# One gathered tile of eight replaced by one-hot masks and matmuls over a table in SBUF (graph network, message rounds)

**Profiler page.** One profiled execution on the slowest core, in us unless ns is written; L12 is line 12 of the kernel. 1 busy time (PEld: TensorE's weight loads), 2 busy tenths in 40 slices (PEclk: granted clock), 3 DMA queues, 4 the chain that ended last, 5 costly groups with the idle time before them and its releaser, 6 DMA issues.

```text
span 9983.5 us, 134249 instructions
## 1 busy us (share of the span) xinstructions
PE 4455.4 (45%) x35424; PEld 3082.9 (31%) x35425; DVE 4159.8 (42%) x7125; ACT 2405.8 (24%) x3541; POOL 7408.3 (74%) x7827
## 2 busy tenths in 40 slices
PE   5666666656666666566666662222221221111111
PEld 3444444444444444344444441111111111111111
DVE  4444444444444444444444443333333333333333
ACT  2222222222222222222222221222211222222222
POOL 6777777767777777677777776777777767777776
PEclk8666666666666666676766775555555555555555
DMA  2111111111111111111111111111111111111111
GB/s 61 34 34 34 34 33 34 34 32 34 34 34 34 34 34 34 32 41 40 41 40 33 41 39 30 34 34 34 34 32 29 33 32 28 28 28 28 28 27 27
DMA packets 520951, 339.21 MB, mean 34 GB/s; under 512 B 305797, under 2 KB 382758, under 8 KB 520726
## 3 DMA queue, kind: packets, MB, share of 16 engines
q0 software_dynamic: 250080, 256.58, 13.6%
q1 hardware_dynamic: 231160, 49.72, 2.4%
q10 hardware_dynamic: 39648, 32.12, 1.0%
HBM read 301.68 MB, written 32.11 MB: 33 GB/s over the span
## 4 chain that ended last, share of the span: by engine, by line
POOL 68%; issue 25%; PE 3%; DVE 1%; ACT 1%; POOLq 1%; DMA 0%; DVEq 0%; ACTq 0%; SPq 0%
POOL gath L425 68%; PE pre L622 0%; PE sums L630 0%; POOLq L422 0%; PE pre L638 0%; DVE hot L809 0%; PE hotT_ps L615 0%; PE pre L740 0%; DMA gath<-msg_table,idx 0%; DVEq L317 0%; PE x_sums L682 0%; POOLq L313 0%; POOLq L432 0%; ACT rel_buffer L555 0%; PE pre L689 0%
## 5 line engine op out<-in xcount | busy, mean ns | idle before, releaser
L425 POOL DMA_INDIRECT gath<-msg_table,idx x4689 | 4446.6, 948 | 1524.7 <-issue 1520.8
L425 POOL DMA_INDIRECT gath<-rel_table,idx x3126 | 2959.1, 947 | 1030.1 <-issue 1029.8
L630 PE MATMUL sums<-m,hot 128*128 128x192 bf16 x7840 | 1388.4, 355 | 2240.3 <-DVE m L1068 2227.0
L630 PEld LDWEIGHTS sums<-m,hot 128*128 128x128 bf16 x7840 | 1044.3, 142 | 2410.1 <-DVE m L1068 2300.5
L809 DVE TENSOR_TENSOR hot<-col_ps,dst_rel 128x1024 bf16<-128x1024 f32 x980 | 1194.6, 1219 | 655.1 <-PE sums L630 519.3
L864 DVE TENSOR_TENSOR pre<-pre,gath 128x512 f32<-128x512 f32 x588 | 411.5, 700 | 1888.7 <-SPq L365 1692.1
L469 ACT ACTIVATE m<-pre 128x512 bf16<-128x512 f32 x588 | 351.1, 597 | 3249.4 <-DVE pre L864 3230.8
L622 PE MATMUL pre<-a,hotT 128*128 x14112 | 843.9, 228 | 535.2 <-ACT hotT L457 535.1
L638 PE MATMUL pre<-w_e_diag,attr 128*128 (+1 forms) x1176 | 954.3, 905 | 211.4 <-issue 185.5
L615 PE MATMUL hotT_ps<-ident_b,hot 128*128 128x128 bf16 x4704 | 481.5, 263 | 1126.3 <-DVE hot L809 1124.9
L622 PEld LDWEIGHTS pre<-a,hotT 128*128 128x128 bf16 x14112 | 739.0, 121 | 651.5 <-issue 626.5
(11 more groups left out here) (125 smaller groups left out, 3455.1 us busy)
## 6 DMA issues: line engine op xcount, KB each, us to landing
gath<-msg_table,idx POOLq DMA_INDIRECT x4689
gath<-rel_table,idx POOLq DMA_INDIRECT x3126, 2.4
attr<-in_edge_attr SPq DMA_DIRECT2D x588, 64.0 KB
rel_table<-rel_buffer ACTq DMA_DIRECT2D x98, 256.0 KB
idx<-src_sb SPq DMA_DIRECT2D x588, 4.0 KB
idx<-rel_sb SPq DMA_DIRECT2D x392, 4.0 KB, 1.7
msg_table<-b_rows ACTq DMA_DIRECT2D x21, 224.0 KB, 2.5
xaT<-in_xT SPq DMA_DIRECT2D x1, 1568.0 KB
```

Source lines behind the costliest of these rows:

```text
L425: pool.indirect_dma_start(gath[:, b * TILES + u, :], None, table, bass.IndirectOffsetOnAxis(ap=idx[b][:, u:u + 1], axis=0)).then_inc(S["ga ...
L630: last = nc.tensor.matmul(to[:, 0:3 * D], hots[:, u, :], parts[:, u, :], start=u == 0, stop=u == TILES - 1)
```

**Timings so far.**

| | before |
|---|---|
| time, median of three runs | 9965.48 us (9963.98 to 9975.13) |
| profiled execution, its own time | 9985.34 us |
| span of its trace | 9983.5 us |
| GpSimd busy | 7408.3 us (74%) |
| TensorE busy | 4455.4 us (45%) |
| VectorE busy | 4159.8 us (42%) |
| ScalarE busy | 2405.8 us (24%) |
| share of the chain that ended last | GpSimd 68%, issue 25%, TensorE 3% |
| granted TensorE clock, message rounds (3000 to 5000 us) | 0.68 of full speed |
| granted TensorE clock, relational rounds (7000 to 9000 us) | 0.51 of full speed |
| VectorE's one-hot matrix of 1,024 columns (L809), all rounds | x980, 1219 ns each |
| sums of a further window (L630, x_sums), eight matmuls each | x1920, so 240 in 980 chunk passes |

**Reference program.**

```python
for l in range(3):                                   # message rounds
    m_in = concatenate([x[dst], x[src], edge_attr], axis=1)
    m = relu(m_in @ msg_w[l] + msg_b[l])
    agg = segment_sum(m, dst, num_segments=n)
    x = relu(concatenate([x, agg], axis=1) @ upd_w[l] + upd_b[l])
x = layernorm(x0 + x)
for bases, coef, wself, bias in layers:              # relational rounds (two)
    W = einsum('rb,bio->rio', coef, bases)
    msgs = einsum('ni,rio->rno', h, W)[etype, src]
    h = segment_sum(msgs, dst) + h @ wself + bias
out = layernorm(x + h)
```

**Modification.** In the message rounds GpSimd gathers seven tiles of a chunk. For the eighth, the table's source parts `b_rows` are split before each round into three bf16 parts, `b3`, kept in SBUF. A node number is split into a row of a window, a window modulo 4 and a block of four windows. VectorE builds a mask (`build_mask`) that holds for each of the 13 blocks and each edge a one-hot column over the 128 rows; TensorE multiplies it with the four windows of each block and the three parts (`find`: 39 matmuls of up to 256 columns), adding up in the PSUM tile `found`; VectorE then chooses one window of the four (`pick`) and writes the rows into `gath`. The edges' row numbers come for each chunk by a DMA that spreads 128 numbers over all partitions. `sums` has one PSUM buffer instead of two, and `squares` shares the memory of `a_rest`.

```diff
+FETCHED = TILES - 1
+CANDIDATES = 4
+    STEPS_HI = -(-NW // CANDIDATES)
...
+        b3 = sb("b3", [P, 3, NW, D], BF16)
...
+        row = [sb(f"row{q}", [P, P], F32) for q in range(2)]
+        mask = [sb(f"mask{q}", [P, STEPS_HI, P], BF16) for q in range(2)]
+        picked = sb("picked", [P, CANDIDATES, D], F32)
...
-        sums = [pb(f"sums{q}", [P, TILES * D]) for q in range(2)]
+        sums = pb("sums", [P, TILES * D])
+        found = pb("found", [P, TILES * D])
-        col_ps = pb("col_ps", [P, P])
+        col_ps = pb("col_ps", [P, P + STEPS_HI])
...
+            def load_row(c, n, q):
+                sp.wait_ge(mask_built, n - 1)
+                sp.dma_start(row[q][:, :], row_dram[ds(c, 1), :].to_broadcast([P, P])).then_inc(row_loaded[q], 16)
...
                         if S is M:
                             load_attributes(c + 2, rnd * NCH + c + 2, b % 2)
+                            load_row(c + 3, rnd * NCH + c + 3, (b + 1) % 2)
...
                     for b in range(BUFFERS):
-                        gather(M, msg_table[l % 2], l, i, b, "z_done")
+                        gather(M, msg_table[l % 2], l, i, b, "z_done", FETCHED)
...
+            def split_rows(l):                       # ScalarE
+                act.wait_ge(msg_stored, 16 * NG * (l + 1))
+                act.wait_ge(found_done, NCH * l + 1)
+                with act.Fori(0, NG) as j:
+                    group = b_rows[:, ds(j * GROUP, GROUP), :]
+                    act.activation(b3[:, 0, ds(j * GROUP, GROUP), :], group, ACT.Copy).then_inc(split_hi, 1)
+                    act.wait_ge(split_rest, NG * l + j + 1)
+                    act.activation(b3[:, 1, ds(j * GROUP, GROUP), :], group, ACT.Copy).then_inc(split_mid, 1)
...
+            def find(q, steps):                      # TensorE
+                for i in steps:
+                    wins = min(CANDIDATES, NW - CANDIDATES * i)
+                    for k in range(3):
+                        last = nc.tensor.matmul(
+                            found[:, 0:wins * D], mask[q][:, i, :],
+                            b3[:, k, CANDIDATES * i:CANDIDATES * i + wins, :].rearrange("p w d -> p (w d)"),
+                            start=i == 0 and k == 0, stop=i == STEPS_HI - 1 and k == 2)
+                return last
...
                 nc.tensor.matmul(pre[q][:, :], attr[q][:, :],
                                  w_e_diag[:, ds(l, 1), :].rearrange("p a d -> p (a d)"), start=True, stop=False)
+                pe.wait_ge(mask_built, n + 1)
+                pe.wait_ge(found_taken, n + 1)
+                find(q, range(STEPS_HI // 2))
                 pe.wait_ge(M["hot_built"], n + 1)
                 pe.wait_ge(M["hotT_copied"], n + 1)
                 transposes(hotT_ps, hot[q]).then_inc(M["hotT_done"], 1)
+                find(q, range(STEPS_HI // 2, STEPS_HI)).then_inc(found_done, 1)
...
-                    pe.wait_ge(S["agg_added"], n + 1)
+                    pe.wait_ge(S["agg_added"], n + 2)
                     pe.wait_ge(S["lo_done"], n + 3)
-                    sum_up(sums[q], hot[q], m3[q]).then_inc(S["sums_done"], 1)
+                    sum_up(sums, hot[q], m3[q]).then_inc(S["sums_done"], 1)
...
+            def build_mask(q, loads):                # VectorE
+                dve.wait_ge(row_loaded[q], 16 * loads)
+                nc.vector.tensor_tensor(mask[q][:, :, :], lows,
+                                        row[q][:, :].unsqueeze(1).to_broadcast([P, STEPS_HI, P]),
+                                        ALU.is_equal).then_inc(mask_built, 1)
+
+            def pick(n, c):
+                dve.wait_ge(found_done, n + 2)
+                nc.vector.tensor_tensor(picked[:, :, :], found[:, 0:CANDIDATES * D].rearrange("p (w d) -> p w d", d=D),
+                                        picks[:, ds(c, 1), :].rearrange("p a w -> p (a w)").unsqueeze(2)
+                                        .to_broadcast([P, CANDIDATES, D]), ALU.mult).then_inc(found_taken, 1)
+                dve.wait_ge(found_taken, n + 2)
+                nc.vector.tensor_reduce(gath[:, ds((c % BUFFERS) * TILES + FETCHED, 1), :]
+                                        .rearrange("p a d -> p (a d)"),
+                                        picked[:, :, :].rearrange("p w d -> p d w"),
+                                        AX.X, ALU.add).then_inc(found_picked, 1)
+                dve.wait_ge(found_picked, n + 1)
...
             def msg_front(n, m, q, c, win):
                 z = pre[q][:, :].rearrange("p (u d) -> p u d", d=D)
+                pick(n, c)
                 dve.wait_ge(M["pre_done"], n + 3)
                 dve.wait_ge(M["rows_ready"], n + 1)
...
                 nc.vector.tensor_tensor(m3[q][:, :, 2 * D:], z, m3[q][:, :, D:2 * D],
                                         ALU.subtract).then_inc(M["lo_done"], 1)
+                build_mask(q, m + 2)
                 add_extra(M, visits_b, c, n, q, w0, w1)
```

More of the change, by code:

```diff
@@ L34, with gnn_kernel @@
 EPS = 1e-5
-def gnn_kernel(nc, xT, x_rows, src, dst, etype, dst_rows, edge_attr,
+def gnn_kernel(nc, xT, x_rows, src, dst, etype, dst_rows, src_rows, edge_attr,
                msg_w, msg_b, upd_w, upd_b,
@@ L53, in gnn_kernel @@
     LAST = [min(max(-(-edges // P) - (NCH - BUFFERS + b) * TILES, 1), TILES) for b in range(BUFFERS)]
-    GATHERS = [(QUADS - 1) * TILES + n for n in LAST]
+    MSG_LAST = [min(n, FETCHED) for n in LAST]
+    STEPS_HI = -(-NW // CANDIDATES)
+    NODE_BITS = (NP - 1).bit_length()
+    CANDIDATE_BITS = (CANDIDATES - 1) * P
+    assert LAYERS == 3
     assert QUADS > 1
@@ L61, in gnn_kernel @@
     LATE = 3 + LAYERS + 4 * RLAYERS
-    LOADED = 16 * 3
+    LOADED = 16 * 4
     FIRST_LOADED = 16 * (1 + 3 * LAYERS)
@@ L81, in gnn_kernel @@
         base_dram = nc.dram_tensor("base_dram", [NCH], F32).ap()
+        row_dram = nc.dram_tensor("row_dram", [NCH, P], F32).ap()
         src_sb = sb("src_sb", [P, NCH * TILES], I32)
@@ L148, in gnn_kernel @@
             .rearrange("p (a e) -> p a e", a=2)
+        spare = rel_buffer[:, :, :].rearrange("p k d -> p (k d)")
+        src_last = spare[0:PAIRS, 2 * CHUNK:2 * CHUNK + 2 * P].bitcast(I32)
+        row_f = spare[0:PAIRS, 2 * CHUNK + 2 * P:2 * CHUNK + 4 * P]
+        candidate = spare[:, 2 * CHUNK + 4 * P:2 * CHUNK + 4 * P + NCH].bitcast(I32)
+        picks = sb("picks", [P, NCH, CANDIDATES], BF16)
+        row = [sb(f"row{q}", [P, P], F32) for q in range(2)]
+        mask = [sb(f"mask{q}", [P, STEPS_HI, P], BF16) for q in range(2)]
+        picked = sb("picked", [P, CANDIDATES, D], F32)
+        lo_id = sb("lo_id", [P, STEPS_HI], I32)
         zeros = sb("zeros", [P, GROUP, D], F32)
-        squares = sb("squares", [P, GROUP, D], F32)
+        squares = a_rest
         mean = sb("mean", [P, GROUP], F32)
@@ L159, in gnn_kernel @@
         pre = [pb(f"pre{q}", [P, TILES * D]) for q in range(2)]
-        sums = [pb(f"sums{q}", [P, TILES * D]) for q in range(2)]
+        sums = pb("sums", [P, TILES * D])
         x_sums = pb("x_sums", [P, TILES * D])
-        col_ps = pb("col_ps", [P, P])
+        found = pb("found", [P, TILES * D])
+        col_ps = pb("col_ps", [P, P + STEPS_HI])
         T_ps = [pre[0][:, :], hotT_ps[:, :, :].rearrange("p a b -> p (a b)").bitcast(F32)]
-        upd_ps = [sums[1][:, :], x_hotT_ps[:, :, :].rearrange("p a b -> p (a b)").bitcast(F32)]
+        upd_ps = [x_sums[:, :], x_hotT_ps[:, :, :].rearrange("p a b -> p (a b)").bitcast(F32)]
         rows_ps = x_sums[:, 0:GROUP * D].rearrange("p (w d) -> p w d", d=D)
@@ L168, in gnn_kernel @@
                  for s, (a, b) in enumerate(HALF)]
-        rel_ps = [T_ps[0], T_ps[1], upd_ps[0]]
+        rel_ps = [T_ps[0], T_ps[1], upd_ps[1]]
         loaded = sem("loaded")
@@ L179, in gnn_kernel @@
         setup_dve = sem("setup_dve")
+        rows_made = sem("rows_made")
+        rows_stored = sem("rows_stored")
+        picks_made = sem("picks_made")
+        row_loaded = [sem(f"row_loaded{q}") for q in range(2)]
+        mask_built = sem("mask_built")
+        found_done = sem("found_done")
+        found_taken = sem("found_taken")
+        found_picked = sem("found_picked")
+        split_hi = sem("split_hi")
+        split_rest = sem("split_rest")
+        split_mid = sem("split_mid")
+        split_lo = sem("split_lo")
         def chunk_sems(k):
@@ L332, in _ @@
             sp.dma_start(src_sb[:, :], src).then_inc(loaded, 16)
+            sp.dma_start(src_last, src_rows.rearrange("(p a) e -> p (a e)", a=2)).then_inc(loaded, 16)
             sp.wait_ge(const_pool, 1)
@@ L358, in load_attributes, with gathered @@
                              ).then_inc(M["attr_loaded"][q], 16)
+            def load_row(c, n, q):
+                sp.wait_ge(mask_built, n - 1)
+                sp.dma_start(row[q][:, :], row_dram[ds(c, 1), :].to_broadcast([P, P])).then_inc(row_loaded[q], 16)
             def chunks(S, rnd, rows, following):
-                def gathered(i, b, tiles=TILES):
```

(71 more changed lines are left out.)

**Estimate beforehand.** The prediction took TensorE to bound the message rounds: 588 chunks x 10.3 us + 300 us of stops + 50 us of table splitting = 6400 us instead of 5971, about 400 us more. It forecast 10350 us, between 9800 and 10950.

**Effect.** The edit cost 3.8% of the run time.

The changed kernel takes 10345.72 us (median of four runs, 10339.67 to 10352.44) against 9964.73 us before (median of four): a ratio of 1.038, 95% interval 1.0362 to 1.0398, so 381 us slower.

A forecast was written before the change was run, and what follows sets the result against it.

The forecast's parts named there:

- GpSimd's gathers paced the rounds: Message rounds: eight gathers set 10.15 us per chunk; seven would need 8.9 us, the kernel about 9220 us by gathers alone.
- the bottleneck moves to TensorE: Message rounds: with 39 more matmuls TensorE needs 10.3 us per chunk, more than GpSimd's 8.9, even at the high clock.
- A plain chunk: TensorE's work without a second window: 4.7 us for new matmuls, perhaps 4.3 for present work, 0.4 for issue gaps.
- runner-up: VectorE's loop in message rounds: a mask of about 2.0 us and two small operations bring it close to 9 us.
- A second window: A quarter of the chunks repeat TensorE's transposes, expansion and sums for a second window: 0.9 us on average.
- the 21 stops: Update-step stops in message rounds, hidden before by slack, now show: about 15 us each, 300 us.
- the splitting of the table with 50 us: Before each message round, splitting the table into bf16 parts costs about 16 us, 50 us in all.
- The other side: Message rounds: hidden weight loads and a high clock throughout give 9.2 us chunks, kernel near 9600 us; faster 0.22.

**Why the time was right and the engine wrong.**

**Main cause.** The new work on VectorE, more than that on TensorE, made the loop of the engines longer than the gathers take. With seven gathers and nothing in place of the eighth the kernel took 9306 us; with the masks and picks alone added 10376 us; with the matmuls alone added 9737 us; with both 10346 us, against 9965 us before. Once the loop is that long, the freed gather buys nothing: with the eighth gather put back beside all of the new work the kernel took 10293 us. The matmuls have a smaller share: with a third of them left out the kernel took 10219 us, 127 us less. How the rest divides isn't shown exactly, because the kernel with no matmuls ran at a lower TensorE clock (0.64 against 0.95). (Beside these runs the kernel before was measured again, at 9976 and 9966 us.)

In what follows an interval is the time from one of VectorE's adds of gathered rows to the next. A "plain" one holds no work for a second window, an "expansion" interval holds the next chunk's expansion for a second window, a "sums" interval the present chunk's sums for it, and a "stop" an update, norm or table step or a change of round.

**The prediction said that GpSimd's gathers paced the rounds and that seven instead of eight could give about 745 us.** Right. With seven gathers and no new work the time fell by 670 us. An estimate of 1.27 us for each of 586 gathers, less 50 us for the later start and the splitting of the table, gives 694 us.

**It said that the bottleneck moves to TensorE, at 10.3 us for a mean chunk, even at the high clock.** This is the step that failed, although the sum came out. The mean of the intervals without a stop is 9.98 us ((2243 + 1401 + 1893) / 555), close to the forecast, but by other terms:

- A plain chunk was put at 9.4 us of TensorE (4.7 for the new matmuls, 4.3 for the older work, 0.4 for gaps). Its loop takes 7.76 us, read where the matmuls stay and VectorE's new work is gone. The 39 matmuls took 2.13 + 2.22 us rather than 4.7, and the older work ran at the high clock (expansion 0.86 us and sums 0.82 us, against 1.61 and 1.47 us in the trace before). What paces a plain chunk is VectorE: 4.08 us from the add to the third split, in which it waits 1.0 us for ScalarE, 0.60 for the split, 1.80 for the mask, 1.55 for the pick, together 8.03 us. With a third of the matmuls left out, at nearly the same clock (0.94 against 0.95), plain chunks stayed at a median of 8.03 us. The two loops lie only 0.3 us apart, so VectorE's work taken away from plain chunks alone would soon meet TensorE's loop.
- The prediction had VectorE's loop as a runner-up "close to 9 us". It counted the operations well (2.0 us for the mask, 1.88 measured). It came out high because the chunk of 6.18 us in the kernel before held 1.4 us in which VectorE idled ahead of the add of rows, and the mask now fills them: the loop grew from 6.18 to 8.03 us, though 2.9 us of operations were added.
- A second window was put at 0.9 us per mean chunk, as extra TensorE work. It costs 2.0 us: expansion intervals are 10.70 us and sums intervals 13.15 us against 8.01 us, so (131 x 2.69 + 144 x 5.14) / 555. Most of that lies on VectorE. In a sums interval the second matrix, the wait for its sums, their addition and 1.5 us of idle time ahead of the pick come to 4.9 us. With the mask moved behind this work the kernel took 10096 us, 250 us less, and 1.47 of the 1.70 us that each sums interval lost are this idle time, which the mask now fills. In an expansion interval VectorE builds the second matrix for 1.3 us. Another 1.3 us there are TensorE's: the second half of the new matmuls stands ahead of the second window's transposes, and the third split waits for them. With a third of the matmuls left out those intervals lost 0.74 us each.

An overestimate of 1.4 us for a plain chunk and an underestimate of 1.1 us for the window border cancelled, most of it; the right total (its terms give 435 us more, it said about 400, and 381 were measured) is luck and no evidence for the mechanism.

**It said that the 21 stops, hidden before, would show with 300 us, and the splitting of the table with 50 us.** Right in size, though by its own rows a stop is worth 12 us and not 15: five intervals of 7.8 us after an update step, against 10.15 us. The 32 intervals with a stop take 706 us, 386 us more than 32 mean chunks; the first add comes 23 us later, and the two changes of round within the message rounds grow by 15.4 and 14.0 us, together 52 us, the last two of them part of the 386. In the kernel before, chunks of 6.2 us made up for a stop; now a mean chunk leaves nothing to make it up with.

**The other side was put at 9600 us: the matmuls hide their weight loads and the clock holds.** Both conditions came true, as far as the traces show: 109 ns from one matmul to the next in the kernel with the matmuls alone (18 of them in 1.97 us), and a granted clock of 0.95 in the middle of the rounds. The time didn't follow, because VectorE's loop wasn't part of that case.

TensorE's clock is the one gift of the change. It stood at 0.68 between 3000 and 5000 us before and at 0.95 after, between its levels of 1.2 and 2.4 GHz. With the matmuls taken out again it stood at 0.64, and plain chunks took 8.43 us instead of 8.01 although there was less work. The Trainium skill, "TensorE: Matmul & The Clock Gate", in Part 1 on the HAM clock gate, says that the throttled state is the default and that activity releases it. The trace agrees: 0.68 with TensorE busy for 1222.58 of 2000 us, 0.95 with 1551.84 of 2000 us.

The place of the mask is an effect of order. VectorE ran the mask to its end before the second window's matrix and then idled ahead of the pick; moving that one instruction behind the second window's work gave 250 us. The Trainium skill, "TensorE: Matmul & The Clock Gate", in "Architectural detail: the array is 16× 32×32, not 1× 128×128", says that ScalarE and VectorE are strict first-in, first-out, and that TensorE can pull weight loads ahead. The order in VectorE's timelines agrees with it.

**What to carry to other kernels.**

When work moves off the pacing engine, write down each other engine's closed loop, from one use of a buffer to the next, with its waits; compare each with the new pace, and for the rare chunk as well as the plain one. When an instruction prepares a later chunk, look on its engine's timeline for a place where that engine idles, and put it there: here the place of one mask was worth 250 us. And check a right total by its terms: here two errors of more than 1 us per chunk cancelled.

**What the runs showed of the hardware.**

More matmuls made TensorE's other work shorter: with 39 more per chunk the granted clock rose from 0.68 to 0.95 and eight sums of 192 columns went from 1.47 to 0.82 us, so that part of their cost came back. An eighth gather per chunk beside the new work cost nothing that shows: 10293 us with eight and 10346 us with seven, and the median gather took 944 ns in both. And VectorE's idle time need not be lost: where it idled for 1.5 us without a wait that the profile shows, an instruction of 1.88 us put there filled the gap, and the interval got 1.70 us shorter.
